# Causal attention on TensorE: the full mask matmul replaced by three extra contraction rows and four 32-column matmuls

### What does this kernel compute?

```python
# L3_xattn: queries from layernorm(x), keys and values from the context (120 keys)
scores = einsum('bhqd,bhkd->bhqk', Q, K) / sqrt(8)
causal = tril(ones((Sq, Sk), bool))
scores = where(causal, scores, -inf)
attn = nan_to_num(softmax(scores, -1), nan=0.0)
out = einsum('bhqk,bhkd->bhqd', attn, V) @ Wo.T

# L3_ffn: its own attention over layernorm(x) (128 keys)
mask = arange(t)[:, None] < arange(t)[None, :]
scores = where(mask, -inf, einsum('bqhd,bkhd->bhqk', q, k))
attn = softmax(scores / sqrt(8), -1)
```

### What was edited?

For the two causal attentions the contraction of the score matmul grows from 96 to 99 rows: three rows of the keys hold mask rows 31, 63 and 95, and three rows of the queries hold a one for queries of quarter 0, 1 or 2. They add `FAR` to all keys beyond the quarter's last query. What remains of the mask, the diagonal blocks, is added by four bf16 matmuls of 32 weight columns that run ahead of the score matmul, each on its own 32 output partitions and 128 columns (for a3 112 to 128, by key class). The full mask matmul is no longer issued. The extra rows are written once at the start of the phase, by ScalarE and its DMA queue.

```diff
+    STEPS = 3 if packed and causal is not None else 0
+    KR = TR + STEPS
...
-            QR = [sb(n_(f"qr{i}"), [TR, 4, GT], F32R) for i in range(2)]
+            QR = [sb(n_(f"qr{i}"), [KR, 4, GT], F32R) for i in range(2)]
...
-        KM = [sb(n_(f"km{i}"), [TR, 4, GB, W], F32R) if packed else ...
+        KM = [sb(n_(f"km{i}"), [KR, 4, GB, W], F32R) if packed else ...
...
                 a = nc.scalar
+                if STEPS:
+                    act.dma_start(far_bf[TR:KR, :], causal[31:96:32, :]).then_inc(far_in, 16)
+                    act.dma_start(own_quarter[TR:KR, :], I["ident"][0:STEPS, 0:4]).then_inc(own_in, 16)
                 norm.scalar(act)
+                if STEPS:
+                    act.wait_ge(far_in, 16)
+                    a.activation(far_rows[TR:KR, :], far_bf[TR:KR, :], ACT.Copy).then_inc(far_wide, 1)
+                    act.wait_ge(own_in, 16)
+                    a.activation(own_rows[TR:KR, :]..., own_quarter[TR:KR, :]..., ACT.Copy).then_inc(far_wide, 1)
+                    act.wait_ge(far_wide, 2)
+                    for t in range(2):
+                        act.dma_start(KM[t][TR:KR, :, :, :]..., far_rows[TR:KR, :]...).then_inc(step_rows, 16)
+                        act.dma_start(QR[t][TR:KR, :, :]..., own_rows[TR:KR, :]...).then_inc(step_rows, 16)
...
                     at_least(pe, sub_ready, n - 1)
+                    if STEPS:
+                        for c in range(4):
+                            w = slice(32 * c, 32 * c + 32)
+                            if own_keys:
+                                out = SC[s % 2][w, 0:W].rearrange("p (j k) -> p j k", k=KN)[:, :, w]
+                                far = addm[:, w].unsqueeze(1).to_broadcast([P, 4, 32])
+                            else:
+                                near = slice(8 * c, min(8 * c + 8, KCLS))
+                                out = SC[s % 2][w, 0:W].rearrange("p (j m k) -> p j m k", j=4, k=KCLS)[:, :, :, near]
+                                far = addm[:].rearrange("p (m k) -> p m k", k=KCLS)[:, :, near]
+                                far = far.unsqueeze(1).to_broadcast([P, 4, STRIDE, near.stop - near.start])
+                            t.matmul(out, R.ident_bf[:, w], far, start=True, stop=False, skip_group_check=True,
+                                     tile_position=(0, 32 * c))
+                        t.matmul(SC[s % 2][:, 0:W], QR[par][:, i, j * P:(j + 1) * P], KM[par][:, i, j, :], start=False,
+                                 stop=True, skip_group_check=True).then_inc(sc_ready, 1)
+                        return
...
+                if STEPS:
+                    pe.wait_ge(step_rows, 64)
                 groups_loop(pe, group, 3 if U == 1 else 1)
```

More of the change, by code:

```diff
@@ L273, in attention_phase @@
             K3 = sb(n_("k3"), [TR, 4, GB, KN])
-            QR = [sb(n_(f"qr{i}"), [TR, 4, GT], F32R) for i in range(2)]
+            QR = [sb(n_(f"qr{i}"), [KR, 4, GT], F32R) for i in range(2)]
         CTX = [sb(n_(f"ctx{i}"), [P, GB, KN]) for i in range(2)] if not own_keys else None
         slots = sb(n_("slots"), [TR, 4] if packed else [P, 4, STRIDE])
-        KM = [sb(n_(f"km{i}"), [TR, 4, GB, W], F32R) if packed else sb(n_(f"km{i}"), [P, GB, U, W]) for i in range(2)]
+        KM = [sb(n_(f"km{i}"), [KR, 4, GB, W], F32R) if packed else sb(n_(f"km{i}"), [P, GB, U, W]) for i in range(2)]
         VW = D if hepos else NH * 32
@@ L303, in attention_phase @@
             addm = sb(n_("addm"), [P, KN], BF16)
+        if STEPS:
+            far_bf = sb(n_("far_bf"), [KR, KN], BF16)
+            far_rows = sb(n_("far_rows"), [KR, KN])
+            own_quarter = sb(n_("own_quarter"), [KR, 4])
+            own_rows = sb(n_("own_rows"), [KR, P])
+            far_in, far_wide, own_in, step_rows = (sem(n_(x)) for x in ("far_in", "far_wide", "own_in", "step_rows"))
         v_biased = sem(n_("v_biased"))
@@ L347, in masked_keys @@
                 eng.wait_ge(k3_in[i], 48 * (g + 1))
-                v.tensor_tensor(KM[par][:, i, :, :].rearrange("p b (j k) -> p b j k", k=KN),
+                v.tensor_tensor(KM[par][0:TR, i, :, :].rearrange("p b (j k) -> p b j k", k=KN),
                                 K3[:, i, :, :].unsqueeze(2).to_broadcast([TR, GB, 4, KN]),
@@ L651, in _ @@
                 a = nc.scalar
+                if STEPS:
+                    act.dma_start(far_bf[TR:KR, :], causal[31:96:32, :]).then_inc(far_in, 16)
+                    act.dma_start(own_quarter[TR:KR, :], I["ident"][0:STEPS, 0:4]).then_inc(own_in, 16)
                 norm.scalar(act)
+                if STEPS:
+                    act.wait_ge(far_in, 16)
+                    a.activation(far_rows[TR:KR, :], far_bf[TR:KR, :], ACT.Copy).then_inc(far_wide, 1)
+                    act.wait_ge(own_in, 16)
+                    a.activation(own_rows[TR:KR, :].rearrange("p (c t) -> p c t", t=32),
+                                 own_quarter[TR:KR, :].unsqueeze(2).to_broadcast([STEPS, 4, 32]), ACT.Copy).then_inc(far_wide, 1)
+                    act.wait_ge(far_wide, 2)
+                    for t in range(2):
+                        act.dma_start(KM[t][TR:KR, :, :, :].bitcast(F32).rearrange("p i b (j k) -> p (i b j) k", k=KN),
+                                      far_rows[TR:KR, :].unsqueeze(1).to_broadcast([STEPS, 64, KN])).then_inc(step_rows, 16)
+                        act.dma_start(QR[t][TR:KR, :, :].bitcast(F32).rearrange("p i (b t) -> p (i b) t", t=P),
+                                      own_rows[TR:KR, :].unsqueeze(1).to_broadcast([STEPS, 16, P])).then_inc(step_rows, 16)
                 act.wait_ge(keys_first_in, 16 * n_first)
```

### What did one profiled run look like?

How to read it: one execution, slowest core, us unless ns; L and a number is a source line. 1 busy time by engine, 2 the same in 40 slices (tenths; PEclk the granted TensorE clock), 3 DMA queues, 4 the chain that set the end, 5 groups by cost and what they waited for, 6 DMA issues and landing times. The chain is left out here.

```text
span 4258.2 us, 95393 instructions
## 1 busy us (share of the span) xinstructions
PE 3539.6 (83%) x31830; PEld 2463.6 (58%) x31831; DVE 3346.6 (79%) x6141; ACT 2332.4 (55%) x4244; POOL 1570.1 (37%) x911
## 2 busy tenths in 40 slices
PE   6983979999599899993058849999499998799999
PEld 3552646667476566662046626666365666677777
DVE  7888879998898788885035578888687877788888
ACT  2432657775376566651035536777566665466665
POOL 2210045553000454533744435554254443222222
PEclk9985989998699899995579969999699999799999
DMA  1002122222000222220112142221221112100000
GB/s 63 16 31 103 76 61 64 62 65 63 13 0 6 63 60 57 60 69 13 52 56 62 57 123 62 58 60 49 69 50 47 46 47 73 40 13 12 15 15 15
DMA packets 158984, 209.04 MB, mean 49 GB/s; under 512 B 37820, under 2 KB 109824, under 8 KB 155585
## 3 DMA queue, kind: packets, MB, share of 16 engines
q1 hardware_dynamic: 150593, 189.40, 16.4%
q0 software_dynamic: 8192, 16.92, 1.2%
HBM read 53.09 MB, written 42.21 MB: 22 GB/s over the span
## 5 line engine op out<-in xcount | busy, mean ns | idle before, releaser
L704 ACT ACTIVATE a_p<-a_p 128x480 f32<-128x480 f32 x832 | 501.8, 603 | 517.7 <-DVE a_p L552 515.2
L348 POOL TENSOR_TENSOR a_km<-a_k,a_slots 96x1920 fp32r<-96x1920 f32 x186 | 631.9, 3416 | 176.9 <-DMA a_k<-a_kh 176.9
L547 DVE TENSOR_REDUCE a_mx<-a_sc 128x4 f32<-128x480 f32 (+1 forms) x832 | 542.6, 652 | 124.4 <-PE a_sc L792 95.1
L552 DVE TENSOR_TENSOR a_p<-a_sc,a_mx 128x480 f32<-128x480 f32 x832 | 531.4, 639 | 18.8
L710 ACT ACTIVATE a_pt<-a_tp 120x512 f32<-120x512 f32 x832 | 487.7, 586 | 81.6 <-PE a_tp L801 76.6
L801 PE MATMUL a_tp<-ident,a_p 128*120 128x128 f32 x3328 | 509.7, 276 | 4.1 <-ACT a_p L704 2.3
L801 PEld LDWEIGHTS a_tp<-ident,a_p 128*120 128x120 f32 x3328 | 399.6, 138 | 90.0 <-ACT a_p L704 27.5
L786 PE MATMUL a_sc<-a_km,a_qr 96*128 96x480 f32 x768 | 395.1, 514 | 32.3 <-DMA a_qr<-a_ql 29.4
L825 PE MATMUL a_nd<-a_pt,a_vm 120*32 120x128 f32 x6656 | 354.6, 285 | 0.0
L825 PE MATMUL a_nd<-a_pt,a_dm 120*32 120x128 f32 x6656 | 334.4, 273 | 0.0
L1767 ACT ACTIVATE f_s<-f_pu 128x512 f32<-128x512 f32 x256 | 153.4, 599 | 212.6 <-PE f_pv L1249 212.6
(11 more groups left out here) (429 smaller groups left out, 8911.6 us busy)
## 6 DMA issues: line engine op xcount, KB each, us to landing
a_qr<-a_qh SPq DMA_DIRECT2D x384, 64.0 KB, 2.0
a_k<-a_kh SPq DMA_DIRECT2D x384, 60.0 KB, 2.0
a_ctx<-in_ctxT SPq DMA_DIRECT2D x64, 240.0 KB, 2.7
a_qr<-a_ql SPq DMA_DIRECT2D x192, 64.0 KB, 2.0
a_k<-a_kl SPq DMA_DIRECT2D x192, 60.0 KB, 2.0
dispatched<-f_empty SPq DMA_DIRECT2D x8, 1040.0 KB, 21.1
f_xr<-dispatched SPq DMA_DIRECT2D x32, 260.0 KB, 2.6
chosen<-f_none SPq DMA_DIRECT2D x8, 1024.0 KB, 11.9
```

The lines of the kernel that those rows point to most:

```text
L348: v.tensor_tensor(KM[par][:, i, :, :].rearrange("p b (j k) -> p b j k", k=KN), K3[:, i, :, :].unsqueeze(2).to_broadcast([TR, GB, 4, KN]), ...
L547: v.tensor_reduce(mx[:], view, AX.X, ALU.max).then_inc(mx_ready, 1)
L552: v.tensor_tensor(PR[s % 4][:].rearrange("p (h k) -> p h k", k=k), view, mx[:].unsqueeze(2).to_broadcast([P, heads, k]), ALU.subtract).the ...
L704: a.activation(PR[s % 4][:], PR[s % 4][:], ACT.Exp).then_inc(exp_ready, 1)
```

### How long did it take before?

| what | value |
|---|---|
| median of 3 runs | 4264.2 us (4257.89 to 4265.51) |
| profiled execution | 4260.05 us, its span 4258.2 us |
| whole span, busy | PE 3539.6 us, DVE 3346.6 us, ACT 2332.4 us, POOL 1570.1 us |
| a3, 2600 to 2900 us: busy | PE 299.85, DVE 257.53, ACT 210.72, POOL 157.46 us; granted clock 1.00 |
| a3, 2600 to 2900 us: score steps | 160 in 300 us, so 60.0 us for the 32 of a loop turn |
| s3, 3200 to 3500 us: busy | PE 281.53, DVE 234.93, ACT 191.03, POOL 151.18 us; granted clock 0.95 |
| s3, DVE waiting for the mask matmul | 62.1 us of these 300 |

### What was expected?

Both causal attentions were taken as bound by TensorE where the change acts. From 4264 us, 112 off for mask matmuls, 56 on for narrow ones, 4 for the start and 50 for reloads gave 4262 us, range 4203 to 4300.

### Did it help?

The kernel now needs 0.96% more time.

The changed kernel takes 4305.6 us (median of 4 runs, 4304.3 to 4310.1) against 4264.9 us for the kernel before on the same chip: slower by 41 us, ratio 1.0096 with a 95% interval of 1.0084 to 1.0108. That lies above the range that was given, and the forecast of no clear difference was wrong.

What follows compares the result with a forecast made beforehand.

Steps and rivals of the forecast that it cites:

- the forecast of no clear difference: Whole kernel: 4262 us predicted from 4264, with a chance of 0.19 for a time within 0.2%.
- the reload that was foreseen: First causal attention: six added instructions per step make TensorE's loop reload its instructions, seven turns, 50 us given back.
- the gain of 56 us from narrow for full mask matmuls: Both causal attentions, 512 score steps: removed full mask matmuls take off 112 us, four narrow ones per step add 56 us.
- Just under the limit: First attention's TensorE loop: close to the second's reloading body, so 192 more instructions per turn should tip it over.
- The start was put at 4 us: Start of each causal attention: ScalarE's extra copies and DMA issues ahead of the first key eviction, 2 us each.
- The strongest way to a slower result: First attention's loop tips over and four narrow matmuls overlap poorly, about 0.2 us together; near 4310 us, no separate chance.
- the three added contraction rows cost nothing: Score matmuls of both causal attentions: the three extra contraction rows were priced at nothing.

### Why was the prediction wrong?

The prediction was 4262 us (4203 to 4300): 112 us off for the removed mask matmuls, 56 us on for the narrow ones, 50 us on for a reload of the first attention's loop, 4 us on for the start. The kernel took 4305.6 us.

The main cause of the 41 us is the reload that was foreseen. In the changed kernel, with 192 more TensorE instructions per loop turn, the loop of the first causal attention no longer stays resident: instruction packets there rise from 5 to 50, and at each of the six jumps back TensorE stands still for about 3.6 us and then runs for some microseconds at a lower granted clock (0.60 on average in 4 us behind one stop). With TensorE's program written out instead of looped, the attention's steps fall from 515.5 to 477.8 us, and the changed kernel comes within 12.7 us of the kernel before written out in the same way (4237.0 against 4224.4 us).

**The step that failed is the gain of 56 us from narrow for full mask matmuls.** It priced the removed matmul and the added ones and multiplied by 512 steps. In plain steps it was even too low: 1.64 to 1.49 us, 0.15 saved instead of 0.11. But in eight of a group's 16 steps an output or projection matmul, full width, stands between the value group and the next score matmul. Before, the score matmul followed it at the same width. Now a narrow group stands between two full-width matmuls: the step with an output matmul grew from 1.88 to 2.02 us, and the four with a projection went from 9.0 to 10.1 us together. In the first attention losses and gains cancel: with both loops written out, so without reloads, a group takes 30.1 us before and after. In the second it takes 31.1 and 30.8 us. Over both attentions that is about 6 us gained, not 56, and with the slower first groups about 1 us is left (477.8 us against 476.8 in the first attention, 2 us less in the second). That the order is the cause was shown by issuing the narrow matmuls, with the wait for their score buffer, directly behind the value matmuls: the step with an output matmul fell to 1.73 us, a group of the first attention from 30.1 to 27.8, and the kernel from 4305.6 to 4265.7 us. The Trainium skill, "TensorEngine Tiling (Array Packing)", Key Properties, states that "Changing tiling mode (not just tile) drains the TensorE". The trace agrees: 0.41 us from the start of the output matmul to that of the narrow group behind it, 0.25 us to that of a full-width matmul.

**The reload was sized at 50 us and measured 36 to 38.** The prediction took seven turns at 7.2 us, the difference between the turns of the two attentions, 68.4 and 60.0 us, less 1.2 for wider tiles. The loop jumps back only six times, and the first turn has no stop. Moving the second attention's loop by 80 instructions removed its reloads and left 62.3 us per turn, against 60.3 in the first attention: the wider tiles are worth 2.0 us and the reload 6.0. In the changed kernel the first attention's turn is 66.2 us with the reload and 60.1 written out, 6.1 us for each.

**The reason given for the reload was half right.** "Just under the limit" was taken as a matter of length. The move by 80 instructions, body unchanged, took away 54 of 132 instruction packets and all stops of the second attention, and the kernel before then took 4228.4 us instead of about 4262. So placement counts too. The changed kernel both lengthens the first attention's loop and moves it, since the written-out group ahead of the loop has grown as well; which of the two tipped it over is not shown. The Trainium skill, "Runtime: NRT & Kernel Launch", Instruction fetch mechanics, gives TensorE's instruction memory as 128 KiB or 2048 instructions, refilled in blocks of 256; the packets here, 3.10 MB in 189, are 16 KB each. By its figures, as an estimate, a loop would have to touch no more blocks than the memory holds, eight, which a shift can decide. The same section has a taken branch outside a window of two pages force a fetch; that does not hold here. With the loop written out, 39 packets come in 380 us of the first attention of the kernel before, about six for the 60.2 us of a turn, and yet the loop of this length ran with 5 packets in 380 us.

**The start was put at 4 us and costs about 14, and about 5 more in the first groups.** From the first projection to the first score the first attention takes 27.2 instead of 17.8 us, and the second starts 4.5 us later; with the loops written out the first group of each attention grew by 2.7 and 2.3 us. The prediction counted copies and issues on ScalarE. The four issues of the constant rows held ScalarE for 8.3 us, and the first key eviction came 7.7 us later. But with these issues moved behind the first evictions the eviction was on time, and the first score came 27.5 us after the first projection all the same, now waiting for the key and query transfers. This points to the transfers of the three constant rows, which keep about two of 16 DMA engines busy at 18 GB/s; no kernel without them was run.

The strongest way to a slower result was named as reload plus narrow matmuls that cost as much as what they replace, near 4310 us. The time came out there, but by luck and by another mechanism: the narrow matmuls did overlap (0.17 us for four), the loss came from what stands before them, and the reload cost less and the start more than in that sum. That the three added contraction rows cost nothing is borne out: from the score matmul's start to the next matmul's it takes 0.33 us before and 0.32 after.

What stays open: whether moving VectorE's layernorm would end the wait of TensorE once per turn in the second attention when the narrow matmuls are ahead, and the exact rule of residency. No loop of the changed kernel was made resident by placement alone; that was not tried.

### What carries over to other kernels?

Price a matmul by what stands before and behind it in each kind of step, not in the plain one alone: here a narrow group between two full-width matmuls cost more than the same group next to other narrow ones. A change that adds instructions to a long hardware loop can cost a reload in every turn; look at the instruction queue's packets per stage and at stops by "issue" at the turn's first instruction, and move the loop or write it out before anything else, since here that was worth 33 us or more to the kernel before. Count the jumps back and not the turns. Small constant transfers into a few partitions may not be free when they run beside transfers that the start waits for: here the start was 9.4 us longer, and issuing them later did not help.

### What did the runs show of the hardware?

A loop whose body did not change lost all its reloads when it was moved by 80 instructions: 132 to 78 instruction packets, and the attention from 528.7 to 493 us. Each jump back with a reload costs a stop of 3.2 to 3.9 us and some 2 to 2.5 us more behind it, where the granted clock is lower: 6.0 to 6.1 us in all. From the start of a full-width output matmul to the next start it takes 0.16 us longer when a narrow group follows than when another full-width matmul does (0.41 against 0.25 us). Two ways to order the same step differ by 0.29 us (2.02 and 1.73 us). DMA into three partitions ran at 18 GB/s with about two of 16 engines busy.
